# Two attention layers and a mixture of experts on eight cores: orders in slot tables, the last group's values with the probabilities stationary, the gate product in pieces

## The chip, the cores and the metric

The kernel runs on the eight cores of one Trainium2 chip. Each core computes one batch element of 256 tokens and 128 channels with all weights; the cores exchange nothing. The time is that of the slowest core, in microseconds of the device.

## The reference

```python
h = layernorm(x) * (1 + ca) + sa                     # sa..gb = silu(c) @ wmod
x = x + ga * attention0(h)                           # 16 heads of 8, causal
h = layernorm(x) * (1 + cb) + sb
h1 = layernorm(h) * ln1_g + ln1_b                    # the block inside
x2 = h + attention1(h1) @ w_o + b_o                  # 16 heads of 8, no mask
h2 = layernorm(x2) * ln2_g + ln2_b
ew = softmax of the two largest of (h2 @ gate_w + gate_b)
moe = sum over 8 experts of ew_e * (relu(h2 @ W1_e + b1_e) @ W2_e + b2_e)
x = x + gb * (x2 + moe)
```

The gates `ga` and `gb` keep their sign and have at least 0.25 in magnitude. All is float32.

## The kernel before

There are three stages: attention layer 0 (causal), attention layer 1, and the experts. Each engine has a hand-written program of its own (`@block.tensor` and so on), and the engines meet at semaphores. Within an attention layer `attention(L)` runs, on each of TensorE, VectorE and ScalarE, through 22 steps; tables such as `PLACED_AT`, `SECOND_AT`, `SHIFTED_AT` and `VALUES_AT` say in which step which piece stands, in one sequence for all engines. So the order on an engine is what the tables give, and an engine that waits holds up all that stands behind.

The 16 heads are four groups of four; a head of a group has 32 rows of the array for its scores, and 32 columns for its values. The pieces on TensorE are these.

- Placing (`place_parts`, L816): four products bring a group's queries and keys, each in a high and a low part, to the rows of its heads. ScalarE and VectorE copy the results to `k_stack` and `q_stack`.
- Row scores (`scores_rows`, L852 to L857): queries by keys, for a row maximum on VectorE (L621, L622, L624). In layer 0 a full-width product (L852) puts the mask first. Two banks hold them in turn.
- Shift (`shift_queries`, L870 to L875): the maximum of each query is turned into a row of the stacked queries, by an identity and by f32 products with `peak` as the stationary operand. ScalarE splits the maximum before (`shift_split`, L431) and copies the result after (`shift_out`, L437).
- Column scores (`scores_cols`, L890 to L895): keys by shifted queries, for the exponential on ScalarE (L447), which gives `probs`. In layer 0 POOL masks the first twelve heads' results, and L890 the last four.
- Values (`weighted_values`, L918 and L921): the padded values are stationary, the probabilities move, the four heads of a group side by side in the array's columns. The key tile is the outer loop. The result is transposed: ScalarE copies it (`y_out`), TensorE turns it back (`y_transposes`, L934), and VectorE divides by the sum of probabilities (`y_normalize`, L630).
- The gate product (L945): one product of 512 columns for four of the six modulation vectors, behind the first placing of layer 0.
- Fillers (`keep_clock`, L772): products of zeros that keep TensorE active. `CLOCK` gives those between the stages and `TAIL`, `TAIL_Y` and `TAIL_WO` those in the later steps of a layer, in units of 128 columns.

A layer ends with two transposes of the normalised values (L786), the copy `yT_out` on ScalarE (L459), and the output product (L976). VectorE adds the residual (L654), and its norms with POOL's rstd (L296) lead to the next stage. POOL also splits each expert's weights into a high and a low part (L301, L304), two experts early, one in layer 0 and five in layer 1.

```python
for n in range(STEPS):
    if n < HEADS:
        scores_rows(L, n)
    if n in PLACED_AT:
        place_parts(L, PLACED_AT[n])
    for h in SECOND_AT.get(n, ()):
        scores_cols(L, h)
    if n in SHIFTED_AT:
        shift_queries(L, SHIFTED_AT[n])
    for g, t in VALUES_AT.get(n, ()):
        weighted_values(L, g, t)
```

## Time and profile before

| | us |
|---|---|
| median of three runs (lowest, highest) | 142.76 (142.47, 143.36) |
| the profiled execution's own time | 142.65 |
| its span on the slowest core, core 7 | 140.9 |
| spans of the eight cores | 136.0 to 140.9 |
| mean granted clock of TensorE, cores | 0.745 to 0.787 |
| busy on core 7: TensorE, VectorE, ScalarE, POOL | 126.6, 62.3, 56.3, 57.7 |

All views are of core 7, the slowest, where nothing else is said. Times in a view are microseconds from the start of the span. The granted clock is 1.00 at 2.4 GHz and 0.50 at 1.2 GHz. PE is TensorE's products, PEld its weight loads, which overlap the products. An f32 product (not rounded to f32r) appears as two records, so `x8` in a row of values is four products. In a row of the timeline the time after the start is that of one piece or of a merged run, and it can overlap with the next row, since products are pipelined: the difference of two starts is the better price.

### The profile page before, as it was taken

How to read it: one execution, taken by the hardware profiler on the slowest of the kernel's cores; microseconds unless marked ns; L12 is line 12 of the kernel's file. 1: busy time of each engine (PE TensorE's matmuls, PEld its weight loads, DVE VectorE, ACT ScalarE, POOL GpSimd, SP SyncE). 2: the span in 40 equal slices, each digit the busy share in tenths (PEclk: the TensorE clock that was granted, in tenths of full speed). 3: DMA queues.
4: the chain of work that ended last, by engine and by line, in shares of the span. 5: the costliest groups of instructions: out<-in, count | busy, mean ns of one | idle time of the engine just before them, and what ended most of it. 6: DMA issues, size and time to landing. Idle time of an engine off the chain costs nothing.

```text
span 140.9 us, 1987 instructions; the slowest of 8 cores (136.0 to 140.9 us)
## 1 busy us (share of the span) xinstructions
PE 126.6 (90%) x691; PEld 87.8 (62%) x691; DVE 62.3 (44%) x179; ACT 56.3 (40%) x133; POOL 57.7 (41%) x68
## 2 busy tenths in 40 slices
PE   6399999999999988778989999999757999999993
PEld 1376676846665644355866566454326899999882
DVE  6525644353400025646643434010254596776671
ACT  4443422433414311033144436244201968777720
POOL 7490997224449002399999910000041000232240
PEclk9999955555555569998555555555896999999999
DMA  3779532200000400003000000000000000000001
GB/s 63 186 139 332 221 143 66 93 2 0 0 0 0 156 0 0 2 0 120 29 0 0 5 0 0 0 0 0 5 0 0 0 0 2 5 0 0 0 2 37
DMA packets 3050, 5.67 MB, mean 40 GB/s; under 512 B 592, under 2 KB 1888, under 8 KB 3040
## 3 DMA queue, kind: packets, MB, share of 16 engines
q1 hardware_dynamic: 2896, 5.48, 12.8%
q8 instruction: 5, 0.08, 0.3%
q10 hardware_dynamic: 144, 0.07, 0.2%
q14 instruction: 5, 0.04, 0.1%
HBM read 5.41 MB, written 0.13 MB: 39 GB/s over the span
## 4 chain that ended last, share of the span: by engine, by line
PE 49%; issue 20%; POOL 17%; DVE 6%; DMA 3%; ACT 3%; POOLq 1%; SPq 0%; DVEq 0%; ACTq 0%
POOL W_low L304 8%; PE bank L999 7%; POOL W_high L301 7%; PE bank L1042 6%; PE bank L853 4%; PE bank L875 3%; PE bank L891 3%; PE bank L921 3%; PE bank L852 3%; DMA cols<-in_cols 3%; PE bank L816 2%; PE bank L772 2%; PE bank L854 2%; POOL rstd L296 2%; PE bank L934 1%
## 5 line engine op out<-in xcount | busy, mean ns | idle before, releaser
L447 ACT ACTIVATE probs<-bank 128x384 f32<-128x384 f32 (+1 forms) x32 | 16.8, 544 | 24.1 <-PE bank L892 13.8
L304 POOL TENSOR_TENSOR W_low<-W,W_high 128x1024 fp32r<-128x1024 f32 x8 | 18.8, 2350 | 0.6
L772 PE MATMUL bank<-warm 128*128 128x512 bf16 (+3 forms) x53 | 16.8, 426 | 1.1 <-DVE warm L534 1.1
L296 POOL TENSOR_TENSOR rstd<-var_eps,minus_half 128x2 f32<-128x2 f32 x4 | 2.8, 708 | 34.4 <-DVE var_eps L545 34.4
L301 POOL TENSOR_TENSOR W_high<-W,one 128x1024 fp32r<-128x1024 f32 x8 | 15.1, 1893 | 3.7 <-DMA W<-in_experts 3.7
L624 DVE TENSOR_REDUCE peak<-bank 128x2 f32<-128x512 f32 x16 | 10.8, 691 | 13.2 <-PE bank L857 13.0
L503 ACT ACTIVATE probs<-bank,cols 128x256 f32<-128x256 f32 x32 | 13.3, 467 | 5.6 <-PE bank L999 5.6
L715 DVE TENSOR_TENSOR k_stack<-probs,q_stack 128x512 fp32r<-128x512 f32 x16 | 11.7, 736 | 5.7 <-ACT q_stack L510 5.4
L630 DVE RECIPROCAL y_inv<-bank 128x8 f32<-128x8 f32 x8 | 1.6, 206 | 23.6 <-PE bank L934 23.6
L921 PE MATMUL bank<-probs,v_pad 128*32 128x256 f32 x96 | 12.1, 634 | 0.0
L621 DVE TENSOR_REDUCE peak<-bank 128x1 f32<-128x128 f32 x16 | 4.7, 292 | 14.8 <-PE bank L854 14.8
L875 PE MATMUL bank<-ident,peak 128*128 128x128 f32 x32 | 11.0, 472 | 0.0
L1042 PE MATMUL bank<-q_stack,W_high 128*128 128x256 f32 x32 | 9.9, 308 | 0.4 <-DVE k_stack L715 0.3
L772 PEld LDWEIGHTS bank<-warm 128*128 128x128 bf16 x53 | 6.0, 115 | 6.5 <-issue 2.4
L341 POOL TENSOR_SCALAR_AFFINE_SELECT probs<-probs 128x256 f32<-128x256 f32 x12 | 5.1, 448 | 11.6 <-ACT probs L447 11.6
L999 PE MATMUL bank<-h_high,W_high 128*128 128x256 f32 x32 | 9.8, 305 | 0.0
L856 PE MATMUL bank<-k_stack,q_stack 32*128 32x256 f32 x16 | 8.2, 535 | 1.4 <-ACT k_stack L418 0.8
L999 PE MATMUL bank<-h_high,W_low 128*128 128x256 f32 x32 | 9.4, 295 | 0.0
L999 PE MATMUL bank<-h_low,W_high 128*128 128x256 f32 x32 | 9.2, 294 | 0.0
L1042 PE MATMUL bank<-q_stack,W_low 128*128 128x256 f32 x32 | 9.0, 282 | 0.0
L1042 PE MATMUL bank<-k_stack,W_high 128*128 128x256 f32 x32 | 9.0, 282 | 0.0
L875 PEld LDWEIGHTS bank<-ident,peak 128*128 128x128 f32 x32 | 8.7, 333 | 0.0
(184 smaller groups left out, 289.6 us busy)
## 6 DMA issues: line engine op xcount, KB each, us to landing
W<-in_experts SPq DMA_DIRECT2D x8, 512.0 KB, 5.9
wmod<-in_L_wmod SPq DMA_DIRECT2D x1, 256.0 KB, 4.3
w_in<-in_w_in SPq DMA_DIRECT2D x1, 192.0 KB, 3.7
w_in<-in_L_ffn_w_qkv SPq DMA_DIRECT2D x1, 192.0 KB, 6.5
rows_bc<-in_rows SPq DMA_DIRECT2D x1, 132.0 KB, 5.1
x_in<-in_x SPq DMA_DIRECT2D x1, 128.0 KB, 2.3
wmod<-in_L_wmod SPq DMA_DIRECT2D x1, 128.0 KB, 3.5
w_out<-in_L_attn_Wo SPq DMA_DIRECT2D x1, 64.0 KB, 4.0
```

The costliest lines, as they stand in the source:

```text
L301: pool.tensor_tensor(W_parts[0][:, e, :], W[:, e % W_RING, :], one[:, 0:1].to_broadcast([P, WIDE]), ALU.mult).then_inc(w_high, 1)
L304: pool.tensor_tensor(W_parts[1][:, e, :], W[:, e % W_RING, :], W_parts[0][:, e, :], ALU.subtract).then_inc(w_low, 1)
L447: act.activation(p[:, 0:width], col_bank[n % 2][:, 0:width], ACT.Exp, scale=SCALE).then_inc(cols_free, 1)
L503: act.activation(hb[:, j, :], up_bank[j][:, 0:T], ACT.Relu, bias=cols[:, NV + e * NJ + j:NV + e * NJ + j + 1]).then_inc(hid_done, 1)
L624: dve.tensor_reduce(to[:, :, 0], src[:, :].rearrange("p (t k) -> p t k", t=NT), AX.X, ALU.max).then_inc(rows_free, 2)
L715: dve.tensor_tensor(hp[1][:, js, :], hb[:, js, :], hp[0][:, js, :], ALU.subtract).then_inc(low_done, 1)
L772: pe.matmul(ps[:, 0:P * m], warm[:, :], warm[:, None, :].to_broadcast([P, m, P]), start=True, stop=True)
L856: pe.matmul(ps[:, 0:T], q[:, 0:P], k[:, :], start=True, stop=True, tile_position=at)
L875: ins = pe.matmul(turn_bank[:, P * t:P * (t + 1)], peak[g % 2][:, t, :, :].rearrange("p c w -> p (c w)"), ident[:, :], start=False, stop=T ...
L921: ins = pe.matmul(ps, v_pad[L][:, t, n, :], p[:, T * t:T * (t + 1)], start=(t == 0), stop=(t == 1), tile_position=(0, 32 * c), skip_group_ ...
L999: return pe.matmul(up_bank[j][:, 0:T], W_parts[wp][:, e, P * j:P * (j + 1)], h3_parts[hp][:, :], start=(p == 0), stop=(p == 2))
L1042: ins = pe.matmul(down_bank[e % DOWN][:, 0:T], W_parts[wp][:, e, DFF + C * j:DFF + C * (j + 1)], hid_p[e % 2][hp][:, j, :], start=(j == 0 ...
```

## The change

The steps are gone. Every engine now has a table of slots for each layer (`PE_ROWS`, `PE_COLS`, `ACT_EXPS`, `DVE_MAX` and others), which gives its own order; the two layers have different ones. The parts that matter here:

- The last group's values (`last_values`) take the probabilities as the stationary operand, head by head, and nine columns of values move. The result comes out with queries on partitions, so it is neither copied nor turned; `y_normalize` reads it from the bank. The other three groups keep the old form, in one piece, with the heads as the outer loop instead of the key tiles.
- The gate product is four products of 128 columns in two pairs among the scores of layer 0. It goes to the value bank, and ScalarE copies it in slot 16.
- No filler stands inside a layer (`PE_HOLD` is empty). Between the layers there are 60 units instead of 80; those at the layer's end (`TAIL`), behind it (30) and ahead of the experts (6) stay, but for one unit.
- The output's two halves go to two banks and leave by ScalarE and VectorE, half each (`yT_out`).
- VectorE copies all of `q_stack` and one `y_sb` for each layer.
- ScalarE issues the load of `cols`, which SP did as its second.
- POOL masks heads 0 to 11 in one go, makes `expert_rows` and the iota after the last rstd instead of at its start, splits no expert in layer 0, and the last expert after that rstd.

```diff
-CLOCK = (20, 2, 6, 80, 6, 30, 6)
-TAIL = [{16: 4, 17: 2, 18: 2, 20: 3, 21: 2}, {16: 3, 17: 4, 18: 4}]
-TAIL_Y, TAIL_WO = (2, 1), (3, 7)
+CLOCK = (20, 2, 6, 0, 60, 6, 0, 30, 6)
+PE_HOLD = ({},
+           {})
+TAIL = ((2, 3), (2, 7))
...
+PE_LAST = ({49: 12, 50: 13, 51: 14, 52: 15},
+           {44: 12, 46: 13, 47: 14, 48: 15})
...
+SPLITS_EARLY, SPLITS_LATE = 2, 1
...
+            act.dma_start(cols[:, :], io["cols"]).then_inc(cols_in, 16)
...
-                for c in range(GH):
-                    n = GH * g + c
-                    ps = values_bank(g)[32 * c:32 * (c + 1), 0:T]
+                for n in range(GH * g, GH * g + GH):
+                    c = n % GH
                     p = probs[:, n % RING, :, :].rearrange("p t q -> p (t q)")
...
+                    for t in range(NT):
+                        of_queries, at = (P, T) if L == 0 and t == 1 else (0, T * t)
+                        ins = pe.matmul(av_bank[32 * c:32 * (c + 1), of_queries:T], v_pad[L][:, t, n, :], p[:, at:at + T - of_queries],
+                                        start=(t == 0), stop=(t == 1), tile_position=(0, 32 * c), skip_group_check=True)
+                ins.then_inc(av_full, 1)
+
+            def last_values(L, n):
+
+                pe.wait_ge(cols_free, L * HEADS + n + 1)
+                if n == HEADS - GH:
+                    pe.wait_ge(rows_free, 2 * (L * HEADS + HEADS))
+                c = n % GH
+                for tq in range(NT):
+                    keys = range(tq + 1) if L == 0 else range(NT)
+                    for t in keys:
+                        at = T if L == 0 and t == 1 else T * t + P * tq
+                        p = probs[:, n % RING, :, :].rearrange("p t q -> p (t q)")[:, at:at + P]
+                        ins = pe.matmul(row_bank[0][:, P * tq + 32 * c:P * tq + 32 * c + HD + 1], p, v_pad[L][:, t, n, 0:HD + 1],
+                                        start=(t == 0), stop=(t == keys[-1]))
+                if n == HEADS - 1:
+                    ins.then_inc(last_full, 1)
...
+            def modulation(m):
+
+                if m == 0:
+                    pe.wait_ge(silu_done, 2)
+                    pe.wait_ge(wmod_in[1], 16)
+                    pe.wait_ge(v_done, 1)
+                ins = pe.matmul(av_bank[:, C * m:C * (m + 1)], silu_bc[:, :], wmod[:, C * (2 + m):C * (3 + m)], start=True, stop=True)
+                if m == 3:
+                    ins.then_inc(mod_full, 1)
...
+            def yT_out(L):
+
+                dve.wait_ge(y2T_full, L * NT + 2)
+                dve.tensor_scalar(yT[L][:, P:T], y2T_bank[1][:, 0:P], cols[:, BV + L:BV + L + 1], None, ALU.add).then_inc(yT_done, 1)
```

TensorE at the start of layer 0, from the last product of the first placing on. Before, the gate product (L945) stands ahead of the first head's row scores (mask, then two products):

```order
L816 MATMUL bank<-part_k_low,place_k_low 128x256
L945 MATMUL bank<-wmod,silu_bc 128x512
L852 MATMUL bank<-mask_qk,ident_bf 128x2x128
L853 MATMUL bank<-k_stack,q_stack 128x128
L854 MATMUL bank<-k_stack,q_stack 128x256
```

After, the second placing (L863) stands there, and the first head's row scores behind it:

```order
L863 MATMUL bank<-part_k_low,place_k_low 128x256
L863 MATMUL bank<-part_q_high,place_q_high 128x256
L863 MATMUL bank<-part_q_low,place_q_low 128x256
L863 MATMUL bank<-part_k_high,place_k_high 128x256
L863 MATMUL bank<-part_k_low,place_k_low 128x256
L892 MATMUL bank<-mask_qk,ident_bf 128x2x128
L893 MATMUL bank<-k_stack,q_stack 128x128
L894 MATMUL bank<-k_stack,q_stack 128x256
```

The gate product has left this place; its first pair (L989) now stands behind the row scores of head 10, ahead of those of head 11 and the column scores of head 4:

```order
L989 MATMUL bank<-wmod,silu_bc 128x128 x2
L892 MATMUL bank<-mask_qk,ident_bf 128x2x128
L893 MATMUL bank<-k_stack,q_stack 128x128
L894 MATMUL bank<-k_stack,q_stack 128x256
L928 MATMUL bank<-q_shift,k_stack 128x256
```

TensorE at the end of layer 0. Before, from the last product of the last column scores: two value groups (L921 and L918, by key tile), the turns of groups 2 and 3 (L934) with fillers between, then the transposes of the normalised values:

```order
L892 MATMUL bank<-q_shift,k_stack 128x128
L921 MATMUL bank<-probs,v_pad 32x256 x4
L918 MATMUL bank<-probs,v_pad 32x128 x4
L921 MATMUL bank<-probs,v_pad 32x256 x4
L918 MATMUL bank<-probs,v_pad 32x128 x4
L772 MATMUL bank<-warm 128x384
L934 MATMUL bank<-ident,y_sb 128x128 x2
L772 MATMUL bank<-warm 128x256
L934 MATMUL bank<-ident,y_sb 128x128 x2
L772 MATMUL bank<-warm 128x256
L786 MATMUL bank<-ident,y_norm 128x128 x2
```

After, from the last head of value group 2 (L952): the column scores of head 15, one pair of turns (L980), and the twelve products of the last group (L967):

```order
L952 MATMUL bank<-probs,v_pad 32x256
L952 MATMUL bank<-probs,v_pad 32x128
L927 MATMUL bank<-mask_kq,ident_bf 128x2x128
L928 MATMUL bank<-q_shift,k_stack 128x256
L929 MATMUL bank<-q_shift,k_stack 128x128
L980 MATMUL bank<-ident,y_sb 128x128 x2
L967 MATMUL bank<-v_pad,probs 128x9 x12
L819 MATMUL bank<-warm 128x256
L1029 MATMUL bank<-ident,y_norm 128x128 x2
```

One value group has moved ahead of the last column scores, the other one is the twelve products, and one pair of turns and two fillers are gone.

## Rows read from the trace of the kernel before

**Rows 1.** The cores: span, and mean granted clock of TensorE.

```profile
core 6: 136.0 us, clock 0.787
core 7: 140.9 us, clock 0.745
```

**Rows 2.** Stretches of core 7: busy us and counts, then clock, DMA share, GB/s.

```profile
11.00:17.80 6.80, 6.61 (x33) 4.15 (x33) 3.73 (x13) 2.79 (x7) 3.39 (x2) 1.00 0.73 261
17.80:51.90 34.10, 33.66 (x176) 21.66 (x175) 9.85 (x36) 11.31 (x28) 16.27 (x21) 0.50 0.13 48
51.90:65.50 13.60, 10.64 (x54) 6.09 (x53) 7.13 (x25) 3.04 (x8) 7.37 (x6) 1.00 0.00 2
65.50:99.70 34.20, 33.05 (x169) 20.62 (x167) 11.13 (x21) 13.38 (x32) 15.80 (x8) 0.50 0.05 15
```

**Rows 3.** The chain of work that ended last: start us, us, what.

```profile
0.81 0.43 SPq L260
...
1.29 3.63 DMA cols<-in_cols
```

**Rows 4.** Timeline of the gate product: start us, us, engine, line, what.

```profile
11.54 1.02 PE L945 MATMUL bank<-wmod,silu_bc 128*128 128x512 f32 x2
11.73 0.48 ACT L418 ACTIVATE k_stack<-bank,cols 128x256 fp32r<-128x256 f32 x1 [1.17 <-PE bank L816]
...
12.39 0.27 PE L852 MATMUL bank<-mask_qk,ident_bf 128*128 128x256 bf16 x1
```

**Rows 5.** Timeline of weight loads, layer 0 and expert stage.

```profile
25.54 0.33 PEld L873 LDWEIGHTS bank<-ident_r,shift_cols 128*128 128x128 f32 x1
25.76 0.54 PEld L875 LDWEIGHTS bank<-ident,peak 128*128 128x128 f32 x2
...
110.15 0.53 PEld L1030 LDWEIGHTS bank<-gate_w,h 128*128 128x128 f32 x4
```

**Rows 6.** The chain in layer 0, filler, score and shift.

```profile
39.07 0.54 PE bank L772
...
43.04 0.40 PE bank L890
```

**Rows 7.** The chain at the end of layer 0.

```profile
47.59 1.01 PE bank L921 x8
...
50.31 0.43 PE bank L772
...
52.42 0.42 PE bank L786 x2
```

**Rows 8.** Timeline of TensorE between the layers.

```profile
53.95 4.48 PE L772 MATMUL bank<-warm 128*128 128x512 bf16 x20
59.20 0.58 PE L795 MATMUL bank<-ident,xn 128*128 128x128 f32 x2 [0.77 <-DVE xn L552]
```

**Rows 9.** Timeline of TensorE in layer 1.

```profile
66.59 0.55 PE L856 MATMUL bank<-k_stack,q_stack 32*128 32x256 f32 x1
...
79.99 0.58 PE L856 MATMUL bank<-k_stack,q_stack 32*128 32x256 f32 x1
80.00 0.58 PE L894 MATMUL bank<-q_shift,k_stack 32*128 32x256 f32 x1
80.37 0.41 PE L857 MATMUL bank<-k_stack,q_stack 32*128 32x256 f32 x1
...
80.72 1.08 PE L921 MATMUL bank<-probs,v_pad 128*32 128x256 f32 x8
...
82.46 0.58 PE L870 MATMUL bank<-q_stack,ident_r 128*128 128x256 f32 x1
...
84.25 0.58 PE L856 MATMUL bank<-k_stack,q_stack 32*128 32x256 f32 x1
...
95.68 3.64 PE L921 MATMUL bank<-probs,v_pad 128*32 128x256 f32 x32
...
100.94 0.41 PE L786 MATMUL bank<-ident,y_norm 128*128 128x128 f32 x2 [0.55 <-issue]
```

More of the change, by code:

```diff
@@ L54 @@
+DVE_NORM = ({22: 0, 23: 1, 27: 2},
+            {20: 0, 21: 1, 23: 2})
+DVE_LAST_Y = ({26: 0},
+              {22: 0})
 POOL_MASKED = 3 * GH
@@ L343, in mask_probs @@
                 ins.then_inc(masked, 1)
-            for n in range(0, min(2 * GH, POOL_MASKED), 2):
+            for n in range(0, POOL_MASKED, 2):
                 mask_probs(n)
@@ L356, in _ @@
             pool.tensor_tensor(gate_diag[:, :], ident[:, :], mod[:, GB, :], ALU.mult).then_inc(diag_done, 1)
-            for n in range(2 * GH, POOL_MASKED, 2):
-                mask_probs(n)
-            for e in range(SPLITS_EARLY, SPLITS_IN_L0):
-                split_expert(e)
             rstd_of(1)
@@ L440, in exps @@
                 act.wait_ge(cols_full, L * HEADS + n + 1)
-                uses = (L * HEADS + n) // RING
-                if uses:
-                    act.wait_ge(av_full, (L * HEADS + n - RING) // GH + 1)
+                used_by = L * HEADS + n - RING
+                if used_by >= 0:
+                    layer, group = used_by // HEADS, used_by % HEADS // GH
+                    if group < GROUPS - 1:
+                        act.wait_ge(av_full, layer * (GROUPS - 1) + group + 1)
+                    else:
+                        act.wait_ge(last_full, layer + 1)
                 width = T + P if L == 0 else 2 * T
@@ L939, in attention @@
                 project_v(L)
+                keep_clock(CLOCK[3 + 3 * L])
                 place_parts(L, 0)
[L941 to L964 removed]
@@ L966, in attention @@
-                keep_clock(TAIL_Y[L], k_bank)
+                stacks = 1
+                for slot in range(PE_SLOTS[L]):
+                    hold_clock(L, PE_HOLD[L].get(slot, 0), stacks)
+                    if slot in PE_ROWS[L]:
+                        scores_rows(L, PE_ROWS[L][slot])
+                    elif slot in PE_COLS[L]:
+                        scores_cols(L, PE_COLS[L][slot])
+                    elif slot in PE_PLACE[L]:
+                        place_parts(L, PE_PLACE[L][slot])
+                        stacks += 1
+                    elif slot in PE_SHIFT[L]:
+                        shift_queries(L, PE_SHIFT[L][slot])
+                    elif slot in PE_VALUES[L]:
+                        weighted_values(L, PE_VALUES[L][slot])
+                    elif slot in PE_TURN[L]:
+                        y_transposes(L, PE_TURN[L][slot])
+                    elif slot in PE_LAST[L]:
+                        last_values(L, PE_LAST[L][slot])
+                    elif slot in PE_MOD[L]:
+                        modulation(PE_MOD[L][slot])
```

271 lines of the change are left out of this document (137 added, 134 removed).

## The prediction

> **What bounds the kernel now.** I read the cores first: the slowest, core 7, takes 140.9 us at a mean granted clock of 0.745, the fastest, core 6, 136.0 us at 0.787 [rows 1]. The cores run the same program, so the spread of 4.9 us goes with the clock. Then the stretches of core 7 [rows 2]: the reader is to see two long ones at a granted clock of 0.50, that is 1.2 GHz, from 17.8 to 51.9 us and from 65.5 to 99.7 us. They are the two attention layers. In both TensorE is busy nearly throughout (33.66 of 34.10 us and 33.05 of 34.20 us), while VectorE and ScalarE are busy for three to four tenths of it. So a layer is the sum of TensorE's pieces at half clock, and a piece counts on the path unless it runs beside another one in a different part of the array. Of the clock I read what went ahead: it was at 1.00 from 11.0 to 17.8 us, with full-width products among the narrow score products, fell while score products ran, and rose again behind the value groups that end the layer at 50.31 us [rows 2, 7].
>
> **The start.** The load of `cols` is issued behind that of `x_in` on SP, 0.48 us later, and its arrival heads the chain of the first 5 us [rows 3]. ScalarE now issues it itself, as its first instruction, and SP's later loads all move up a place. ScalarE's table load moves behind the issue (0.43 us by the row of SP), long before `cols` lands. Bounds: -0.48 and nothing, if the two transfers only share the engines. I take -0.4; the next thing that could be late, the first modulation weights, is issued earlier by the same amount.
>
> **The gate product.** As one product of 512 columns it runs from 11.54 to 12.39 us at full clock, 0.85 us ahead of the first scores [rows 4]. But these need `k_stack`, which ScalarE finishes at 12.21 us, so most of it is covered; what is new is that the second placing fills that hole. Gain between 0 and 0.85, I take -0.5. Its four pieces now stand among the scores of layer 0, at half clock: twice 0.85 is 1.7, and a switch of the array between narrow and full products comes with each pair. I take +1.8 (1.7 to 2.1). ScalarE's copy of it goes from slot 1 to a place where ScalarE idles, and the first value group, which now shares its bank, comes six slots after the last piece.
>
> **Layer 0, the middle.** From 39.07 to 43.04 us stand one filler, one score and one shift with two stalls around it, 3.97 us [rows 6]. In the new order value group 1 and three scores stand between the last row maximum and that shift, so its stalls go. The shift without a stall is 1.79 us [82.46 to 84.25, rows 9], a score at half clock about 0.6: -1.6. The other pieces are the same, in other company; 0 for these (-0.6 to +0.6).
>
> **Layer 0, the end.** Now: two value groups in 2.72 us (47.59 to 50.31), then to 52.42 us two pairs of turns, fillers and the normalising, 4.83 in all [rows 7]. After: one value group 1.36, one pair of turns 0.43 (two transposes at 0.213), and the last group with the probabilities stationary. Causal layer 0 has three products for each of four heads, and an f32 product is two weight loads and two passes, as the pairs in the rows show: 24 loads of 128x128. At half clock such loads start 0.21 to 0.22 apart (25.54 to 25.76, and two in 0.54 of 0.33 each), at full clock four take 0.53 [rows 5]; the 9 moving columns hide behind them. 24 x 0.213 is 5.1. With 0.6 for the normalising (an estimate, what the present end leaves beside turns and fillers) the end is 7.5: +2.7. It waits for no other engine: the exponentials of heads 12 to 15 are done while heads ahead of them load. If the clock were full here it would be +0.1.
>
> The Trainium skill (TensorE: Matmul & The Clock Gate, LDWEIGHTS) gives a load of 128 columns as 128/1.2, about 107 ns, whatever the clock; by that the two ends would take 2.6 and 3.4 us and the sum below would be 6.0 lower. The rows differ: about 0.11 to 0.13 at full clock, 0.21 at half.
>
> **Between the layers.** The output's halves leave by two engines now, but transposes and output product follow an end taken at half clock: +0.2 for each layer (-0.2 to +0.4). The filler is 15 products of 512 columns instead of 20 and is queued ahead of the next transposes. It has from 53.95 to 59.20 us [rows 8]. At full clock 20 take 4.48 us, so it takes 3.3, at half clock 6.6. If the clock rises on the way, it takes 3.3 plus half of the time until the rise: hidden as long as that comes within 4 us. I take +0.4 for the slowest core (0 to 1.2).
>
> **Layer 1, the middle.** From row 4 at 66.59 to the last value groups at 95.68 us are 29.1 us [rows 9]. The same pieces in the new order, at unit prices: four shifts 7.2 (1.79 each), two value groups 3.6 (the last two of them took 3.64 us), two placings 2.3 (four products of 256 columns at 0.213 and the switches, an estimate), two turns 1.2, and the scores. Of these, two in different row groups run together in 0.73 us (79.99 to 80.72). They form seven runs of one or two, 0.75 each, and four runs of four, about 1.2 each because only two banks hold rows: 10.1. In all 24.4, so -4.7: stalls and fillers go, and scores find partners. (-3.5 to -5.5.)
>
> **Layer 1, the end.** Now 95.68 to 100.94, 5.26 us. After: 1.8 for the value group, 0.43, 32 loads at 0.213 are 6.8 (four products for each head, no causal saving), 0.6: 9.6, so +4.4. At full clock +0.8.
>
> **Moved for nothing.** `expert_rows` and the iota leave POOL's start for the place behind the last rstd, with one expert's split behind them; the expert stage asks for them only when the second expert is under way and for the split at its last expert. If that cover were gone, the experts would wait for a split, 4.2 us.
>
> One thing in it could cost much. The value groups now run head by head instead of key tile by key tile, and four heads share a group only side by side, in different columns of the array. In the trace, L894 (the columns of one head) starts at 80.00 while L857, which stands ahead of it in the program, starts at 80.37 behind L856 [rows 9]: a product that waits for its part of the array is overtaken by one that uses another part. So heads 1 to 3 should overtake the second tile of head 0, and I cost the new loop order at nothing.
> The Trainium skill (TensorE: Matmul & The Clock Gate, Packing small matmuls) has products in strict program order in start and end; the rows do not agree.
>
> **The sum.** On the execution's own 142.65 us (span 140.9 and 1.75 around it, 0.1 below the median of the runs): -0.4 - 0.5 + 1.8 - 1.6 + 2.7 + 0.2 + 0.4 - 4.7 + 4.4 + 0.2 = +2.5, so 145.1 us. Read by halves: the orders save 6.3 in the middle of the layers, the stationary probabilities give back 7.1 at half clock.
>
> **The rivals.**
> - Full clock at the ends. If the denser layers lift the clock before the last products, these cost 0.107 a load: -2.6 and -3.5. One end gives 142.5 or 141.6 us, both give 139.0, faster than before. It decides at the granted clock when the first last-group product starts. For it: the value groups have lifted it before at a layer's end [rows 2, 7]. Against it: it took two groups in a row, and one of them is gone.
> - An earlier fall. The gate product was full-width work in the stretch at full clock up to 17.8 us [rows 2, 4]. Without it the clock may fall some 3 us earlier on some core, and 3 us of TensorE's work would take up to 6: +2.5 gives 147.6, and twice that stretch 149 and over. Against it: a placing of four full-width products moves into the same place.
> - A stretch of full clock in the middle of a layer on every core, as the faster cores must have had [rows 1]. With a gain of 1.5 to 1.7, 143.5 us: within 1% of before.
> - Value products in strict order by head. The 32 records of the last row group run four at a time, 0.45 us each; one after the other the 16 of a group take 7.2 us instead of 1.8 in layer 1, and in layer 0, where half of them are half as long, 5.1 instead of 1.4: six groups, over 25 us, 170 us. Against it: the rows above. A partial loss, two heads at a time, would be some 9 us.
>
> **How the numbers follow.** Forecast 0.44, with a range of its own of 143.6 to 146.6; full clock at the ends 0.17 (both 0.09); earlier fall 0.18; a full stretch in the middle 0.14; order by head, whole or part, 0.07. The predicted time is the forecast's, 145.1. The range 141.0 to 149.0 leaves out both ends at full clock, the order by head, and the far edges, about 0.19. A measurement here can tell about 1% from no change, that is 141.3 to 144.2. Faster: both ends and part of one, with mishaps of my prices, 0.15. The same: the rest of one end, the stretch in the middle and the low edge of the forecast, 0.27. Slower: 0.58.
>
> **What would show it.** In the changed kernel's timeline: 24 and 32 loads on the line of the last products, 0.21 apart, with the granted clock at 0.50; the gate pieces near 0.45 each; no stall of TensorE at the shifts; value groups as long as before; `cols` used by about 4.5 us. Wrong if the clock is at 1.00 when the last products run, if it falls before 17 us on the slowest core, or if the four heads of a value group start one after the other.

## The result and the profile after

The changed kernel takes 151.34 us (median of four executions, 150.53 to 152.07) against 142.62 us for the kernel before (four, 141.63 to 143.36): a ratio of 1.066, 95% interval 1.053 to 1.078. It is slower, by more than the forecast of 145.1 us, and above the range of 141.0 to 149.0. Medians here and below are of all executions, ratios and intervals of the fast ones alone, in which neither half of the chip lagged; a dash stands where there is no interval.

The cores of the changed kernel, span and mean granted clock, the slowest and the one with the shortest span:

```profile
core 2: 148.7 us, clock 0.690
...
core 5: 146.8 us, clock 0.697
```

Stretches of core 2 (columns as in [rows 2]: busy us of PE, PEld, DVE, ACT, POOL with their counts, then the clock):

```profile
11.00:15.90 4.90, 4.47 (x23) 2.95 (x23) 3.09 (x10) 1.38 (x4) 3.41 (x2) 1.00 0.77 263
15.90:56.80 40.90, 40.35 (x197) 28.53 (x198) 12.54 (x44) 11.76 (x29) 11.68 (x19) 0.50 0.09 28
56.80:67.10 10.30, 7.69 (x37) 4.25 (x35) 5.89 (x22) 2.59 (x6) 7.17 (x6) 1.00 0.00 1
67.10:108.00 40.90, 39.73 (x197) 28.87 (x198) 14.16 (x34) 12.92 (x29) 16.55 (x9) 0.50 0.09 26
108.00:111.50 3.50, 0.70 (x4) 0.20 (x2) 3.19 (x2) 0.00 (x0) 3.50 (x4) 0.99 0.00 0
111.50:121.70 10.20, 9.51 (x42) 8.87 (x43) 5.96 (x18) 5.24 (x12) 4.49 (x4) 0.50 0.00 0
121.70:148.60 26.90, 24.25 (x182) 22.16 (x181) 16.63 (x39) 15.80 (x36) 5.15 (x7) 1.00 0.02 6
```

The two long stretches at half clock are 40.9 us each where they were 34.1 [rows 2]: the layers are still sums of TensorE's pieces at half clock, and these now reach to their ends and beyond. New are the two lines at 108.0 and 111.5. TensorE is busy for 0.70 of 3.50 us while VectorE executes two instructions for 3.19 us and POOL is busy throughout; then the clock falls, and the experts begin with 10.2 us at half clock. In the kernel before the clock had risen at 99.7 us, and the same place had 3.4 us at half clock (106.5 to 109.9).

TensorE's timeline in the changed kernel, at the end of layer 0, in layer 1 and behind it:

```profile
26.17 1.22 PE L989 MATMUL bank<-wmod,silu_bc 128*128 128x128 f32 x4
...
47.82 5.13 PE L967 MATMUL bank<-v_pad,probs 128*128 128x9 f32 x24
52.80 0.37 PE L819 MATMUL bank<-warm 128*128 128x256 bf16 x1
53.51 0.69 PE L1029 MATMUL bank<-ident,y_norm 128*128 128x128 f32 x2 [0.33 <-DVE y_norm L671]
...
55.71 3.96 PE L819 MATMUL bank<-warm 128*128 128x512 bf16 x15
61.01 0.58 PE L842 MATMUL bank<-ident,xn 128*128 128x128 f32 x2 [1.33 <-DVE xn L577]
...
67.22 0.57 PE L896 MATMUL bank<-k_stack,q_stack 32*128 32x256 f32 x1 [0.83 <-DVE peak L649]
...
79.60 1.96 PE L952 MATMUL bank<-probs,v_pad 128*32 128x256 f32 x16
...
95.73 1.88 PE L967 MATMUL bank<-v_pad,probs 128*128 128x9 f32 x8
...
97.92 5.13 PE L967 MATMUL bank<-v_pad,probs 128*128 128x9 f32 x24
...
103.61 0.69 PE L1029 MATMUL bank<-ident,y_norm 128*128 128x128 f32 x2 [0.33 <-DVE y_norm L671]
...
104.84 1.18 PE L1037 MATMUL bank<-w_out,yT 128*128 128x128 f32 x4
105.81 2.89 PE L819 MATMUL bank<-warm 128*128 128x512 bf16 x8
112.18 1.12 PE L833 MATMUL bank<-ident,xn 128*128 128x128 f32 x4 [3.47 <-DVE xn L577]
...
113.58 0.56 PE L1060 MATMUL bank<-h_high,W_high 128*128 128x256 f32 x1
```

The last products (L967) come as 24 and 32 records at about 0.21 us each, two records to a product, and the fillers between the layers (L819 at 55.71) end before the transposes they precede. The row that tells most is the last but one (L833): the transposes of the last norm start 7.34 us behind the output product, after a wait of 3.47 us for `xn`. Before, they started 4.52 us behind it (101.91 to 106.43, the row below).

TensorE, VectorE and POOL at the last norm of the kernel before, with the first norm's two operations on top:

```profile
5.66 0.60 DVE L552 TENSOR_SCALAR xn<-x_in,mean_var,rstd 128x128 f32<-128x128 f32 x2
...
101.91 0.71 PE L976 MATMUL bank<-w_out,yT 128*128 128x128 f32 x4 [0.19 <-ACT yT L459]
...
102.66 0.42 DVE L673 TENSOR_TENSOR xf<-bank,f_bo 128x256 f32<-128x256 f32 x1 [1.82 <-PE bank L976]
...
104.77 0.72 POOL L372 TENSOR_TENSOR xf_gb<-xf,mod 128x256 f32<-128x256 f32 x1
...
104.91 1.46 DVE L552 TENSOR_SCALAR xn<-xf,mean_var,rstd 128x128 f32<-128x128 f32 x2 [0.89 <-POOL rstd L296]
...
105.57 0.72 POOL L375 TENSOR_TENSOR base<-x,xf_gb 128x256 f32<-128x256 f32 x1
...
106.43 1.09 PE L786 MATMUL bank<-ident,xn 128*128 128x128 f32 x4 [2.19 <-DVE xn L552]
...
107.81 0.56 PE L999 MATMUL bank<-h_high,W_high 128*128 128x256 f32 x1
```

VectorE and POOL at the same place in the changed kernel:

```profile
108.17 1.88 POOL L384 TENSOR_TENSOR expert_rows<-ident 16x1024 fp32r<-16x1024 f32 x1
110.02 0.13 POOL L386 IOTA iota_e<- 128x8 f32 x1
110.11 1.92 POOL L323 TENSOR_TENSOR W_high<-W,one 128x1024 fp32r<-128x1024 f32 x1
112.11 2.36 POOL L326 TENSOR_TENSOR W_low<-W,W_high 128x1024 fp32r<-128x1024 f32 x1
...
106.06 0.42 DVE L720 TENSOR_TENSOR xf<-bank,f_bo 128x256 f32<-128x256 f32 x1 [1.38 <-PE bank L1037]
...
108.31 3.81 DVE L577 TENSOR_SCALAR xn<-xf,mean_var,rstd 128x128 f32<-128x128 f32 x2 [0.89 <-POOL rstd L318]
113.33 0.54 DVE L728 TENSOR_SCALAR h<-bank,cols 128x256 f32<-128x256 f32 x1 [1.21 <-PE bank L833]
113.91 0.84 DVE L731 TENSOR_TENSOR h_low<-h,h_high 128x256 fp32r<-128x256 f32 x1
```

The same two operations of 128x128 take 0.60 us in the first norm, 1.46 beside POOL's `xf2_gb` and `base`, and 3.81 beside `expert_rows` and the split. The row shows no longer wait (0.89 us for the rstd both times), only a longer duration; so neither the waits nor the list of releasers names POOL's new work. Of the 2.8 us by which the way from the output product to these transposes grew, the two operations are 2.35 (1.46 to 3.81). The other 0.47 come from the output product itself at half clock, not from POOL: VectorE's first operation behind it (`xf`) starts 1.22 us behind its start where it was 0.75.

Where the 7.7 us between the two spans lie, by the starts of the rows above and of [rows 7, 8, 9] and the spans (the forecast by the terms of the prediction's sum):

| piece of the path | before | after | difference | forecast |
|---|---|---|---|---|
| start to the transposes ending layer 0 | 52.42 | 53.51 | +1.1 | +2.0 |
| on to the transposes of layer 1's norm | 6.78 | 7.50 | +0.7 | +0.6 |
| on to the transposes ending layer 1 | 41.74 | 42.60 | +0.9 | -0.3 |
| on to its output product | 0.97 | 1.23 | +0.3 | +0.2 |
| on to the transposes of the last norm | 4.52 | 7.34 | +2.8 | 0 |
| on to the first product of an expert | 1.38 | 1.40 | 0.0 | 0 |
| on to the end of the span | 33.12 | 35.07 | +2.0 | 0 |

### The profile page after: what moved, and what is told of

Its sections match the earlier page's. It is cut to its first block, busy times and chain, and to the rows that moved or that the text cites. A ratio compares the mean times of both kernels' runs of the same rounds, so it can differ in the third digit from the quotient of the medians.

```text
span 147.6 us, 2008 instructions; the slowest of 8 cores (146.8 to 148.7 us)
## 1 busy us (share of the span) xinstructions
PE 134.3 (91%) x704; PEld 100.6 (68%) x704; DVE 67.4 (46%) x185; ACT 54.2 (37%) x127; POOL 57.5 (39%) x68
## 4 chain that ended last, share of the span: by engine, by line
PE 78%; DVE 10%; issue 4%; ACT 2%; DMA 2%; POOL 1%; POOLq 1%; DVEq 0%; ACTq 0%
PE bank L1060 9%; PE bank L967 8%; PE bank L952 7%; PE bank L1103 7%; PE bank L912 5%; PE bank L863 5%; PE bank L893 3%; PE bank L896 3%; DVE xn L577 3%; PE bank L907 3%; PE bank L928 3%; PE bank L892 2%; PE bank L931 2%; DMA x_in<-in_x 2%; PE bank L894 2%
## 5 line engine op out<-in xcount | busy, mean ns | idle before, releaser
L819 PE MATMUL bank<-warm 128*128 128x512 bf16 (+2 forms) x40 | 14.0, 484 | 1.1 <-DVE warm L559 1.1
L967 PEld LDWEIGHTS bank<-v_pad,probs 128*128 128x128 f32 x56 | 12.3, 332 | 0.2 <-issue 0.2
L967 PE MATMUL bank<-v_pad,probs 128*128 128x9 f32 x56 | 12.1, 357 | 0.0
L359 POOL TENSOR_SCALAR_AFFINE_SELECT probs<-probs 128x256 f32<-128x256 f32 x12 | 4.6, 407 | 16.0 <-ACT probs L472 16.0
L952 PE MATMUL bank<-probs,v_pad 128*32 128x256 f32 (+1 forms) x96 | 10.5, 581 | 0.0
L1060 PE MATMUL bank<-h_high,W_high 128*128 128x256 f32 x32 | 10.4, 327 | 0.0
L912 PE MATMUL bank<-ident,peak 128*128 128x128 f32 x32 | 10.4, 450 | 0.0
L1060 PE MATMUL bank<-h_high,W_low 128*128 128x256 f32 x32 | 10.1, 316 | 0.0
L1060 PE MATMUL bank<-h_low,W_high 128*128 128x256 f32 x32 | 10.1, 321 | 0.0
L819 PEld LDWEIGHTS bank<-warm 128*128 128x128 bf16 x40 | 5.5, 140 | 5.7 <-issue 3.0
```

Source lines behind the costliest of these rows:

```text
L819: pe.matmul(ps[:, 0:P * m], warm[:, :], warm[:, None, :].to_broadcast([P, m, P]), start=True, stop=True)
L912: ins = pe.matmul(turn_bank[:, P * t:P * (t + 1)], peak[g % 2][:, t, :, :].rearrange("p c w -> p (c w)"), ident[:, :], start=False, stop=T ...
L952: ins = pe.matmul(av_bank[32 * c:32 * (c + 1), of_queries:T], v_pad[L][:, t, n, :], p[:, at:at + T - of_queries], start=(t == 0), stop=(t ...
L967: ins = pe.matmul(row_bank[0][:, P * tq + 32 * c:P * tq + 32 * c + HD + 1], p, v_pad[L][:, t, n, 0:HD + 1], start=(t == 0), stop=(t == key ...
L1060: return pe.matmul(up_bank[j][:, 0:T], W_parts[wp][:, e, P * j:P * (j + 1)], h3_parts[hp][:, :], start=(p == 0), stop=(p == 2))
```

## Experiments

The theory: POOL's moved work runs beside the last norm, VectorE's two operations there do not end before POOL's running one does, and the longer pause of TensorE makes the experts start at half clock. The rival: POOL's move is harmless as forecast, and the layer's longer end at half clock brings all of it. The runs were made on several chips of the same kind, where the kernel before had medians of 142.2 to 142.8 us. Ratios are against the kernel before on the same chip; a difference to the changed kernel's 151.34 us is one between chips. The last three columns are of the slowest core of the profiled execution; "experts" is the way from an expert's first product to the end of the span.

| run | median us (range) | ratio to before (95%) | the two operations | output product to last norm | experts |
|---|---|---|---|---|---|
| before | 142.62 (141.63 to 143.36) | | 1.46 | 4.52 | 33.12 |
| changed | 151.34 (150.53 to 152.07) | 1.066 (1.053 to 1.078) | 3.81 | 7.34 | 35.07 |
| after_pool_back | 146.84 (145.89 to 147.56) | 1.036 (1.024 to 1.049) | 1.47 | 5.00 | 32.34 |
| before_pool_moved | 146.18 (145.82 to 146.33) | 1.031 (1.017 to 1.046) | 3.81 | 6.87 | 34.00 |
| after_pool_quiet | 146.39 (144.76 to 147.25) | 1.028 (1.011 to 1.046) | 0.60 | 4.14 | 32.31 |
| before_pool_quiet | 141.06 (140.80 to 141.30) | 0.989 (0.984 to 0.993) | 0.60 | 3.66 | 32.65 |
| after_split_back | 149.12 (148.22 to 149.79) | 1.048 (1.043 to 1.054) | 2.60 | 6.13 | 33.67 |
| after_pool_waits | 150.88 (149.29 to 151.12) | - | 0.60 | 4.14 | 37.07 |
| after_old_values | 144.45 (144.12 to 146.99) | 1.019 (1.005 to 1.033) | 3.81 | 7.34 | 34.04 |
| values_and_pool | 139.84 (138.77 to 141.33) | - | 0.60 | 4.13 | 32.36 |
| values_pool_gate | 138.35 (138.28 to 138.50) | 0.970 (0.965 to 0.975) | 0.60 | 4.14 | 32.69 |

### POOL's order of before in the changed kernel (after_pool_back)

```diff
+            pool.tensor_tensor(expert_rows[:, :, :], ident[0:2 * E, 0:E][:, :, None].to_broadcast([2 * E, E, P]),
+                               ident[0:2 * E, E:2 * E][:, :, None].to_broadcast([2 * E, E, P]), ALU.add).then_inc(consts, 1)
+            pool.iota(iota_e[:, :], pattern=[[1, E]], base=0, channel_multiplier=0,
+                      allow_small_or_imprecise_dtypes=True).then_inc(consts, 1)
             for e in range(SPLITS_EARLY):
                 split_expert(e)
...
             rstd_of(3)
-            pool.tensor_tensor(expert_rows[:, :, :], ident[0:2 * E, 0:E][:, :, None].to_broadcast([2 * E, E, P]),
...
-SPLITS_EARLY, SPLITS_LATE = 2, 1
+SPLITS_EARLY, SPLITS_LATE = 2, 0
```

> The changed kernel with POOL's order of before: expert_rows and the iota at POOL's start again, all splits ahead of the last rstd. Theory (POOL's long operations hold up VectorE's two normalising operations of the last norm, which took 1.98 and 1.91 us beside operations of 1.88 and 1.92 us): the two fall from 3.81 to about 1.5 us together, as before the change (still beside xf2_gb), so -2.3 on the path; the experts then start nearer to the stretch at full clock and lose 0 to 2 us less at half clock. 147 to 149 us, 147.5 taken. Rival (the layer's longer end at half clock alone makes the gap and the slow experts, POOL only happens to run there): 150.5 to 152, the two normalising operations still near 3.8 us.

146.84 us, 4.5 less than the changed kernel and just under the 147 to 149 expected. (The split that the kernel before has in layer 0 stands in layer 1 here.) The two operations take 1.47 us again, and the experts' stage is 2.7 us shorter (35.07 to 32.34), with no part of it at half clock. The rival falls for this part: layer 1 ends no earlier than in the changed kernel (its output product starts at 105.80 us, there at 104.84), and the experts start at full clock all the same.

The eight cores of each execution bear this out. In the changed kernel TensorE's pause ahead of the last norm's transposes is 3.5 to 3.9 us, and the experts take 34.7 to 35.2 us on every core. Here it is 1.1 to 1.7 us, and they take 32.3 to 32.4 on every core. In the kernel before, with a pause of 2.2 us on all of them, they take 32.4 to 33.7.

### POOL's move alone in the kernel before (before_pool_moved)

```diff
-            pool.tensor_tensor(expert_rows[:, :, :], ident[0:2 * E, 0:E][:, :, None].to_broadcast([2 * E, E, P]),
...
-            for e in range(SPLITS_IN_L0, E):
+            for e in range(SPLITS_IN_L0, E - 1):
                 split_expert(e)
             rstd_of(3)
+            pool.tensor_tensor(expert_rows[:, :, :], ident[0:2 * E, 0:E][:, :, None].to_broadcast([2 * E, E, P]),
...
+            pool.iota(iota_e[:, :], pattern=[[1, E]], base=0, channel_multiplier=0,
...
+            split_expert(E - 1)
```

> The kernel before with POOL's move alone: expert_rows, the iota and the last expert's split behind the last rstd; nothing else of the change. Theory (POOL holds up VectorE): the two normalising operations go from 1.47 to about 3.8 us, +2.3 us, and the experts lose up to 2 us more to a half clock: 145 to 147 us. Rival (POOL's move is hidden, as the prediction had it): 142.4 to 143.

146.18 us, 3.7 us slower than before, with nothing else of the change. Timeline of VectorE and POOL:

```profile
104.93 1.88 POOL L366 TENSOR_TENSOR expert_rows<-ident 16x1024 fp32r<-16x1024 f32 x1
...
106.87 1.92 POOL L301 TENSOR_TENSOR W_high<-W,one 128x1024 fp32r<-128x1024 f32 x1
...
105.07 3.81 DVE L553 TENSOR_SCALAR xn<-xf,mean_var,rstd 128x128 f32<-128x128 f32 x2 [0.89 <-POOL rstd L296]
```

The 3.81 us are there to the hundredth. The delay is 2.35 us (4.52 to 6.87), and the experts lose 0.9: together 3.2 of the 3.4 us by which the span grows (140.9 to 144.3).

### Only the split back (after_split_back)

```diff
-SPLITS_EARLY, SPLITS_LATE = 2, 1
+SPLITS_EARLY, SPLITS_LATE = 2, 0
```

> The changed kernel with the last expert's split alone back ahead of the last rstd; expert_rows and the iota stay behind it. Theory (VectorE's operation is held until POOL's running one has ended, whatever that is): the first normalising operation stays near 1.98 us, beside expert_rows of 1.88 on 16 partitions; the second lies beside the iota and xf2_gb and takes 0.8 to 0.9, together 2.8 instead of 3.81 us; 148 to 150 us. Rival (it is the traffic of the 128-partition split that slows VectorE, not an exclusive hold): the first falls to about 1 us, and the two to under 2 us: 147 us, as with all of POOL's order of before.

149.12 us. The first of the two operations alone takes 1.83 us and the second 0.85, 2.60 together:

```profile
108.90 1.88 POOL L384 TENSOR_TENSOR expert_rows<-ident 16x1024 fp32r<-16x1024 f32 x1
...
110.84 0.71 POOL L392 TENSOR_TENSOR xf_gb<-xf,mod 128x256 f32<-128x256 f32 x1
...
109.04 2.60 DVE L577 TENSOR_SCALAR xn<-xf,mean_var,rstd 128x128 f32<-128x128 f32 x2 [0.89 <-POOL rstd L318]
```

The rival, that the traffic of the large split slows VectorE, wanted about 1 us for the first operation and falls: an operation on 16 partitions (1.88 us) holds VectorE as long as one on 128 (1.92 us, 1.91 for the operation beside it in the changed kernel). How much POOL moves is not what counts, but how long its instruction lasts.

### POOL quiet beside the norm (after_pool_quiet, before_pool_quiet)

```diff
+            accumulate(1)
             pool.wait_ge(xf2_done, 1)
             pool.tensor_tensor(xf2_gb[:, :, :], xf2[:, :, :], over_tiles(mod[:, GB, :]), ALU.mult).then_inc(gb_step, 1)
...
-            for e in range(1, E - 2):
+            for e in range(2, E - 2):
                 accumulate(e)
```

The first also has POOL's order of before; the second is the kernel before with this edit alone.

> The changed kernel with POOL's order of before and, besides, xf2_gb and base moved behind the first accumulation of the experts, so that POOL does nothing beside the last norm. Theory (POOL holds up VectorE): the two normalising operations fall to about 0.6 us, as in the first norm, -3.2 us on the path against the changed kernel and -0.9 against the run with POOL's order of before: 146 to 148 us. Rival (only the two moved long operations matter, or a norm of this tensor takes 1.5 us by itself): the same as with POOL's order of before.

> The kernel before with xf2_gb and base alone moved behind the first accumulation of the experts, so that POOL does nothing beside the last norm. Theory (POOL holds up VectorE): the two normalising operations fall from 1.47 to 0.60 us, -0.9 us, and up to 1 us more if TensorE's shorter pause keeps the clock: 141 to 141.7 us. Rival (VectorE's 1.47 us was covered by something else before): 142.3 to 142.7; or slower by up to 0.7 if POOL's two operations then hold up the experts.

146.39 and 141.06 us. In the second kernel's timeline the two operations take what they take in the first norm:

```profile
104.93 0.60 DVE L553 TENSOR_SCALAR xn<-xf,mean_var,rstd 128x128 f32<-128x128 f32 x2 [0.89 <-POOL rstd L296]
```

So 0.86 us of the kernel before were lost in the same way, and 1.8 us of its time came back (142.83 us on this chip); the experts now run at full clock from their first product (33.12 to 32.65 us). In the changed kernel the same 0.86 us are in the trace (5.00 to 4.14), but the medians of 146.84 and 146.39 lie within each other's ranges: the time alone does not tell theory and rival apart there, the operations (0.60 us) do.

### The late work kept late, but behind the norm (after_pool_waits)

```diff
             rstd_of(3)
+            pool.wait_ge(norm_done, 3 * NT)
             pool.tensor_tensor(expert_rows[:, :, :], ident[0:2 * E, 0:E][:, :, None].to_broadcast([2 * E, E, P]),
```

> The changed kernel with one wait added: POOL starts expert_rows, the iota, the last split and what follows only when both normalising operations are done. All of the late work stays late. Theory (the late work is harmless for the experts that use it, as the prediction had it, and costs only because it runs beside the norm): the two normalising operations take 0.60 us, -3.2; but the next operations of VectorE (the conversion of h, 0.54 and 0.42 us) now lie beside expert_rows and one of them takes up to 1.9 us, some of it on the path of the first experts' third products: 147 to 148.5. Rival (the experts are what waits for the late work): 150 to 152.

A miss: 150.88 us. The norm is as short as in the run with POOL quiet (4.14 us), but the experts take 37.07. Timeline of VectorE, POOL and TensorE:

```profile
109.43 1.88 POOL L385 TENSOR_TENSOR expert_rows<-ident 16x1024 fp32r<-16x1024 f32 x1 [0.79 <-DVE xn L578]
...
113.58 2.38 POOL L326 TENSOR_TENSOR W_low<-W,W_high 128x1024 fp32r<-128x1024 f32 x1
...
110.11 0.54 DVE L729 TENSOR_SCALAR h<-bank,cols 128x256 f32<-128x256 f32 x1 [0.75 <-PE bank L834]
110.68 1.07 DVE L732 TENSOR_TENSOR h_low<-h,h_high 128x256 fp32r<-128x256 f32 x1
...
113.62 0.24 DVE L740 MAX8 top<-logits 128x8 f32<-128x8 f32 x2
113.89 2.08 DVE L743 TENSOR_TENSOR t_dif<-top 128x2 f32<-128x2 f32 x1
...
117.31 0.38 PE L1104 MATMUL bank<-q_stack,W_high 128*128 128x256 f32 x1 [2.17 <-DVE k_stack L763]
```

The delay moved on to `t_dif`, a subtraction of two columns: 2.08 us instead of 0.16, until `W_low` ends at 115.96. Behind it in VectorE's order stand the low parts of the first expert's hidden values (`k_stack`), for which TensorE then waits 2.17 us; the clock falls at 118.4 us for 3.4 us. The time lies in the rival's range, but not by its mechanism: TensorE's long wait is for VectorE's `k_stack`, not for what POOL makes. Both of my expectations were too narrow, as the harm was not confined to the norm.

### The last values in the old form (after_old_values)

```diff
-                    elif slot in PE_LAST[L]:
-                        last_values(L, PE_LAST[L][slot])
...
+                weighted_values(L, GROUPS - 1)
+                y_transposes(L, GROUPS - 1)
```

> The changed kernel with the last group's values in the old form in both layers: values stationary, one copy by ScalarE, two transposes, as the other groups; all else as changed. Theory (a 128x128 load costs 0.213 us at half clock, and nothing hides it): layer 0's end loses 24 loads, 5.1 us, and gets a group of values 1.46, a copy 0.4 and the transposes 0.43, -2.8; layer 1's loses 32 loads, 7.0 us, and gets 1.9 + 0.4 + 0.4, -4.2; 144.3 us, 143 to 146. Rival (the ends wait for something else, exponentials or VectorE, so that the loads are partly free): 147 to 151.

144.45 us, 6.9 less than the changed kernel where 7.0 were expected. The loads cost what the rows said (24 in 4.98 us above), but that the total fits so well is partly luck. In the two traces the end of layer 0, from the third value group on, falls from 8.57 to 6.42 us, 2.2 less where 2.8 were expected, and that of layer 1 from 10.49 to 7.65, 2.8 less for 4.2: in the old form TensorE waits 0.62 us for ScalarE's copy in each layer, and 0.55 us for exponentials in layer 1, so a small part of the rival holds. Another 1.0 us comes from the experts (35.07 to 34.04).

### Both causes out, and the gate product (values_and_pool, values_pool_gate)

The first joins the edits of after_old_values and after_pool_quiet. The second puts the gate product back in one piece:

```diff
+                if L == 0:
+                    pe.matmul(col_bank[1][:, :], silu_bc[:, :], wmod[:, 2 * C:6 * C], start=True, stop=True).then_inc(mod_full, 1)
```

> The changed kernel with two parts undone: the last group's values in the old form, and POOL quiet beside the last norm (its order of before, xf2_gb and base behind the first accumulation). If the two causes add up: 144.45 us of the run with the old values, less the 5.0 us that the quiet POOL gave (151.34 to 146.39): 139.5, 138.5 to 141, faster than the kernel before. Rival (the same microseconds were counted twice, in the clock of the experts' first part): 141 to 143.

> As the run before it, and besides the gate product in one piece, right behind the first placing of layer 0, into a score bank. By the prediction's terms (0.5 us there, 1.8 in four pieces at half clock): 1.3 us less, about 138.2. Rival (ScalarE's copy and the bank hold up the second score product, or the clock falls earlier or later by one stretch): the same or up to 1 us slower.

139.84 and 138.35 us against 142.83 for the kernel before on the same chip. The causes add up, and the four pieces cost 1.5 us where the terms gave 1.3 (the executions of the first kernel spread from 138.77 to 141.33 us, so this is rough). The 4.5 us by which the second beats the kernel before are not all from the change: moving `xf2_gb` and `base` is no part of it, and gave the kernel before 1.8 us by itself (141.06 us, on the same chip). What is left of the change (the slot orders, the halved output, `cols` on ScalarE, no fillers inside) is worth about 2.7 us; which of these parts gives how much was not tested.

### `cols` on ScalarE alone (before_cols_act)

```diff
-            sp.dma_start(cols[:, :], io["cols"]).then_inc(cols_in, 16)
...
+            act.dma_start(cols[:, :], io["cols"]).then_inc(cols_in, 16)
```

> The kernel before with the load of cols issued by ScalarE, nothing else. The prediction's step: the first modulation product starts 0.4 us earlier (0 to 0.48). The changed kernel's trace has it 1.0 us earlier (5.79 to 4.79 us, on two cores). If the issue alone does that: first product at 4.8 us, 141.8 us, 141.4 to 142.3. Rival (the first norm, which other edits moved, gives part of it): first product at 5.3 to 5.4 us, 142.2.

Inconclusive: 142.07 us (141.70 to 142.53) against 142.23 (141.64 to 142.65). The first modulation product of the eight cores stands at 5.07 to 5.85 us here, 5.19 to 6.24 in the kernel before and 4.70 to 5.44 in the changed one. The edit does what it should, but another transfer takes over: `cols` now lands 0.2 us ahead of `x_in` on every core (3.1 to 4.0 us, before 3.1 to 5.2), and the chain of the first product runs from `x_in` through VectorE's statistics, in this kernel and in the changed one.

### Fillers in the layers (values_pool_hold, values_pool_lift)

Two cores of after_old_values, core 1 (130.6 us) and core 3, went far ahead of the rest. Core 3 beside the slowest, core 2 (spans, granted clock):

```profile
core 2: 142.5 us, clock 0.713
core 3: 128.0 us, clock 0.853
```

The clock of cores 1 and 3 rose in the middle of both layers, behind shifts and value groups. Both kernels here are values_and_pool with fillers (slot: units of 128 columns) at that place, 2048 and 1536 columns in the two layers in the first, 2560 in each in the second:

```diff
-PE_HOLD = ({},
-           {})
+PE_HOLD = ({30: 4, 33: 4, 35: 4, 37: 4}, {20: 4, 22: 4, 25: 4})   # hold
+PE_HOLD = ({30: 8, 33: 12}, {22: 12, 25: 8})                      # lift
```

> As the run with old values and quiet POOL, with seven fillers of 512 columns between the score products that stand among the second and third shift and the first value groups of each layer. In the run with old values two cores went to full clock in the middle of a layer, behind just such a stretch, and took 130.6 and 128.0 us against 141 to 142.5 for the others. Theory (a stretch of full-width work lifts the clock, and the narrow scores in it are what keeps it from doing so on the other cores): +3.0 us for the fillers at half clock, some 5 to 6 us less for each layer on every core: 130 to 135. Rival (the rise is chance of the moment, not of the work): 142.5, and the spread among cores stays.

> As the run with seven fillers of 512 columns in the layers, but the fillers put together so that full-width work stands close: in layer 0 1024 columns behind the third shift and 1536 behind the first value group, in layer 1 1536 behind the first value group and 1024 behind the third shift. Some 4 us of fillers in all at half clock. Theory (a long enough stretch of dense full-width work lifts the clock on every core): the two layers run from there on at full clock on all cores, 8 us less each, 4 more for fillers: 128 to 133 us, and the spread between cores falls below 5 us. Rival (the rise stays chance for one of the layers on some core): 136 to 141, spread of 8 us and more.

Spread out, the fillers cost time: 143.48 us (142.14 to 143.74) against 139.84 without them, cores from 123.9 to 140.4; the theory's 130 to 135 us is missed. Put together they gain: 135.33 us (132.16 to 136.37) against 142.23 (141.64 to 142.65) for the kernel before, the fastest kernel of the study, though the median lies between the theory's range and the rival's. Its profiled execution is its fastest, 132.16 us; stretches of the slowest core there, core 4:

```profile
15.00:30.00 15.00, 14.83 (x68) 10.44 (x67) 6.72 (x22) 4.71 (x14) 8.74 (x9) 0.56 0.30 105
30.00:46.00 16.00, 15.83 (x125) 9.64 (x124) 5.51 (x20) 6.88 (x16) 4.63 (x12) 0.77 0.01 2
...
62.00:74.00 12.00, 11.53 (x54) 9.19 (x56) 6.52 (x12) 4.10 (x10) 11.77 (x7) 0.50 0.24 81
74.00:93.00 19.00, 16.87 (x128) 9.00 (x124) 5.45 (x15) 9.06 (x20) 7.79 (x4) 0.80 0.00 0
```

In each layer the clock has fallen to 0.50 before the fillers, and it comes back to 1.00 in the middle of the layer, on all eight cores (124.1 to 130.4 us). In layer 0 the rise comes behind the first fillers on every core, at 34.0 to 37.4 us. In layer 1 it comes behind the fillers on cores 0, 3, 4 and 7 (79.4 to 81.8 us), but on cores 1, 2, 5 and 6 it comes just as the first filler of the layer starts (71.6 on core 5, whose first filler starts at 71.76), behind the value group ahead of it: there the fillers of layer 1 did not bring it. In the other three executions the slowest cores had a mean clock of 0.77 to 0.78 and took 133.3 to 134.6 us; so the lift is not certain on every core. The second kernel also has more fillers than the first, so these two runs do not show that it is the closeness that does it.

## Why the prediction was wrong, step by step

Up to the transposes that end layer 1 the terms came out at +2.7 us for +2.3 (the first three rows of the table), in part because their errors cancel. Most of the error lies behind them.

- **Moved for nothing** is the step that failed. I costed POOL's move at 0 because nobody waits for the products of the moved work, and that holds. What I left out is that the work has to run somewhere, and that VectorE is held while it runs. Its price is 2.35 us at the norm and, through a longer pause and a later full clock, 2.0 us in the experts, some 4.3 of the 7.7 for a term of 0; undone, it gives 4.5 back (after_pool_back), and made alone it costs 3.7 (before_pool_moved). My warning price (4.2 us if an expert waited for a split) had nearly the size, by luck, for a mechanism that did not occur. The trace of before held the sign: the same operation at 0.60 us in the first norm and 1.46 in the last, beside two operations of POOL.
- **Layer 1, the middle** was mis-sized by about 1 us: it gained 3.6 us for 4.7. It has three waits for row maxima, 0.83, 0.47 and 0.20 us, where I had written that stalls go; before, there was one of 0.39. Two row banks and VectorE's maximum at 0.69 us are the limit there. Value groups, shifts and placings cost what the rows gave.
- **The ends of the layers** were right in price: 24 loads in 4.98 us (47.82 to 52.80) for 5.1, the whole end of layer 1 with its value group 9.8 for 9.6 (93.12 to 103.61 us, less 0.73 for score products in between). The clock stood at 0.50 in both, so the rival of a full clock at the ends had no part. By the figure of the Trainium skill (TensorE: Matmul & The Clock Gate, LDWEIGHTS) of about 107 ns for a load of 128 columns, the same 24 loads would be an estimated 2.6 us; the trace, with 0.21 us each at half clock, does not agree.
- **The gate product**: a pair takes 1.0 us (26.17 to 27.18, where the next head's mask starts), 2.0 in all for 1.8; putting it back gave 1.5 for 1.3. What its old place and the middle of layer 0 gave together follows from the first row of the table (+1.1), less the start (-1.0), these 2.0 us and the end (+2.8): 2.7 us gained for 2.1. These rows do not tell the two apart.
- **The start** was better than forecast on the profiled cores, 5.79 to 4.79 us, but the cores differ by as much, and the run of that edit alone could not tell it from nothing. `cols` does land earlier; how much of the start that gives stays open, since `x_in` now heads the chain.
- **Between the layers** +0.7 for +0.6, a right sum with wrong parts: the fillers end before the transposes and cost nothing (0.4 forecast), and the 0.7 is all transposes and output product at half clock (0.2 forecast). At the end of layer 1 the same is 0.3 up to the output product and 0.47 behind it, again for 0.2.
- **Value products in strict order**: the 16 records (eight products) of a group take 1.88 us in layer 1 (79.60 to 81.48, where the next score product starts), half of the 3.64 us for 32 in [rows 9]. The heads do overtake one another.
- **Earlier fall**: this did happen, and by the prediction's own sign (before 17 us on the slowest core). On core 2 the clock fell at 15.9 us, 1.9 earlier than on core 7 before; on the eight cores it fell at 15.8 to 18.4 us, where it was 16.4 to 22.6. By the rival's own price (2.5 us for 3) that is an estimated 1.6 us on the slowest core. Yet layer 0 ended 0.9 us earlier than forecast, so it is not what made the kernel slow; what it cost within the layer's sum was not separated.
- **A full stretch in the middle** came on no core of the changed kernel. In the kernel before only core 6 had one (37.2 to 40.6 us), so the reading of [rows 1] was too wide: other fast cores had kept their first stretch at full clock for longer.

Among the rivals none had POOL and VectorE in it, so no chance stood on what happened; the two at the slow side, an earlier fall and the strict order, were both about TensorE.

## What to carry to other kernels

When work is moved to where "nobody waits for it", look at what else runs there at that moment, above all on VectorE when the work is POOL's: compare the duration of the same VectorE operation beside a busy and beside an idle POOL. Work for POOL belongs beside stretches in which VectorE reads PSUM or waits, not behind the rstd of a norm, where VectorE's next two operations are the path. And a stationary operand that is new for every nine moving columns costs a full load each (0.21 us at half clock here): count loads at the clock of that stretch.

## What the runs showed of the hardware

VectorE and POOL exclude one another for some operations, and the time lost shows as duration, not as a wait. A `TENSOR_SCALAR` from SBUF to SBUF (0.30 us a tile) takes 1.98 us beside an operation of 1.88 that began 0.14 us earlier, and a subtraction of two columns takes 2.08 instead of 0.16. The conversion of `h`, whose large operand lies in PSUM (`bank`), took 0.54 us right beside `expert_rows`, as it did without, and MAX8 on `logits` 0.24 beside the split: these are not held. POOL is held in its turn: `xf_gb`, which starts while VectorE's `h_low` (two inputs in SBUF) still runs, takes 0.91 us in the changed kernel instead of 0.72.

The Trainium skill (SBUF — State Buffer, Who interferes with whom) states that VectorE's second pair of SBUF ports is GpSimd's only one and is taken as an exclusive lock; that VectorE needs it in its two-port modes, where whichever issues first has it for the whole instruction, or, beside a GpSimd instruction that reads SBUF, with two SBUF inputs. The traces agree as far as they go: in the rows of 1.98 and 2.08 us POOL's instruction had started first, VectorE's ended 0.02 to 0.24 us behind POOL's, and 16 partitions held it like 128. That VectorE's `TENSOR_SCALAR` runs in such a mode is inferred from this. The order is not always plain: in the kernel before, the record of the second normalising operation starts 0.07 us ahead of POOL's `base` (105.50 and 105.57), and yet it ends behind it.

Of TensorE's clock: in the run with fillers set together among shifts and value groups it rose to 1.00 in both layers on all eight cores of the profiled execution, in layer 1 on four of them at the very start of that layer's fillers; in the run with fillers spread over the same place, and fewer of them, it rose on some cores only. Which of the two differences matters was not tested.
